# Four chained layers on one core: nine of twelve chunks of the expert layer split into fp32r parts, three of the low parts made by accumulating DMAs

## The chip, the core and the metric

The kernel runs on one core of a Trainium2 chip. The metric is the device time of one execution in microseconds (us). Before the change it was 252.56 us, the median of 3 runs (251.46 to 253.33).

## What is computed

Input x is 128 batches of 32 tokens, each with 128 features, and a condition vector per batch. Four layers each add to x:

```python
x = x + _L0_cond_ref(x, ...)   # gated linear recurrence over the 32 tokens of a batch
x = x + _L1_cond_ref(x, ...)   # mixture of experts
x = x + _L2_cond_ref(x, ...)   # (x * y/sqrt(D)) @ weight, scaled per batch and output
x = x + _L3_cond_ref(x, ...)   # x @ (base + xa @ xb.T) with a rank-8 part per batch
```

The expert layer is where the change works:

```python
for e in range(N_SHARED):                      # 2 shared experts, 256 hidden each
    h = silu(x @ s_w1[e].T) * (x @ s_w3[e].T)
    shared_out = shared_out + h @ s_w2[e].T
s = sigmoid(router_in @ W_router.T)            # top 2 of 8 by s + bias
for e in range(N_EXPERTS):                     # 8 experts, 128 hidden each
    h = gelu(x @ r_w1[e].T)
    routed_out = routed_out + h @ r_w2[e].T * gates_full[:, e:e+1]
out = (shared_out / N_SHARED + routed_out) / (N_SHARED + TOP_K)
```

All data are float32.

## The kernel before

Features lie on the 128 partitions and the 4096 tokens on the free axis. They are worked in five tiles of 512, 1024, 1024, 1024 and 512 tokens (`TILES`, t = 0 to 4). The three of 1024 are called wide here.

**Chunks.** The hidden units of the expert layer are 12 chunks of 128 (`NK`): k = 0 to 3 are the shared experts, k = 4 to 11 the routed ones. For each tile TensorE runs `for k in range(NK)`. `fill(t, k)` makes the up-product z into one of three PSUM buffers (`pair`), for k < 4 also the side-product g. ScalarE's `activate` writes silu or gelu of it to `act[k % 4]`. VectorE's `multiply` (L659) multiplies `act` by g, or for k >= 4 by the gate row of the expert (L666). `collect(t, k - 3)` (L907) then adds a chunk's down-product to the PSUM buffer `acc`: a chunk is collected three fills after its own, and the last three of a tile after the first fill of the next one.

**Two kinds of product.** `whole_product` (L850) multiplies float32 operands as they are. `split_product` (L841) multiplies parts: a value is a high part rounded to fp32r plus a low part, and hi*hi, lo*hi and hi*lo are three matmuls per 512 columns. The fills of tiles 1 to 4 are split. Of the collects, chunks k = 6 to 10 of tiles 1 to 4 are split (`SPLIT`), the others whole. For a split chunk ScalarE makes the high part (`round_hidden`, L410, cast at L417) right after the next chunk's `activate`, and VectorE makes the low part by a subtraction (`split_hidden`, L672, at L677) after the next chunk's `multiply`. Both parts have three slots (`LAG`), so a slot is written again only after the chunk three splits earlier is collected.

**Beside the chunks.** While tile t is in its chunks, the recurrence of tile t + 1 (VectorE scans, ScalarE logarithm and exponential), its routing, the projections of tile t + 2, and the last two layers of tile t - 1 are interleaved at chunk numbers written by hand: at `MOD_AT` = 4, `RANK_AT` = 6 and `LAST_AT` = 8 TensorE runs the products of the last two layers, at `SIGMOID_AT` = 9 `logits` and two projections. Each engine runs its own program in this order and waits on semaphores.

**Input of the next tile.** VectorE adds the scanned hidden state to x (`first_residual`, L589, after `multiply` 7). ScalarE then rounds the sum (`round_input`, L425, at k = 8), VectorE makes its low part at k = 9, and `logits` reads the sum.

**Gate rows.** The gates of a tile go to DRAM and come back as eight rows, each broadcast to all partitions (L300, SyncE's queue). Eight buffers hold them, and all eight loads of a tile are issued in one go.

**Weights.** ScalarE rounds 640 columns of the down-weights (`wd_hi`, L500, in tile 0 at k = 10), and VectorE subtracts them to get `wd_lo` (L766, in tile 1).

**Residuals.** The sums after layers 1 to 3 of a tile go to separate buffers x2, x3 and y in `post`, and y goes out from there. GpSimd, after the constants, only writes the seeds of the recurrence.

Of the kernel before, what the change touches and what calls it, by code (L numbers as in the profile page):

```python
# [56 lines left out]
for _t in range(NT):  # L57
    for _k in range(NK):
# [22 lines left out]
def build(nc, xT, w0, w1, w2, w3, cond, condT, wr, vec, rbias, outT, gates_dram):  # L81
    with ExitStack() as ctx:
# [19 lines left out]
        wd_hi = sb("wd_hi", [P, len(SPLIT) * P], F32R)  # L102
        wd_lo = sb("wd_lo", [P, len(SPLIT) * P], F32R)
# [8 lines left out]
        post = sb("post", [P, 3 * T])  # L112
# [5 lines left out]
        g_rows = sb("g_rows", [P, 6, T])  # L118
# [95 lines left out]
        hid_hi, hid_lo = sem("hid_hi"), sem("hid_lo")  # L214
        x0_rounded, x0_split = sem("x0_rounded"), sem("x0_split")
# [47 lines left out]
        def split_count(t, k):  # L263

            return (t - 1) * len(SPLIT) + SPLIT.index(k) + 1

        def split_before(t, k):

            c = split_count(t, k) - LAG - 1
            return (c // len(SPLIT) + 1, SPLIT[c % len(SPLIT)]) if c >= 0 else None  # L270

# [3 lines left out]
        def _(sp):  # L275
# [10 lines left out]
            for t in range(2, NT):  # L286
                sp.dma_start(tile(X, t), tile(xT, t)).then_inc(x_in[t], 16)

            for t in range(NT):
# [5 lines left out]
                for e in range(NE):  # L295
                    if t > 0:
                        sp.wait_ge(gated, (t - 1) * NE + e + 1)
                    elif e >= 6:
                        wait_filled(sp, ("xa", "xb")[e - 6])
                    sp.dma_start(gate_rows[e][:, 0:n], at[e * n:(e + 1) * n].partition_broadcast(P)).then_inc(  # L300
                        gates_in[e], 16)
                if t > 0:
                    wait_drained(sp, f"last{t - 1}")
                    sp.dma_start(tile(outT, t - 1), y[:, 0:TILES[t - 1][1]]).then_inc(y_out, 16)
            for h, c in END_PIECES:
                sp.wait_ge(end_y, h + 1)
                sp.dma_start(tile(outT, END)[:, c], y[:, c]).then_inc(y_out, 16)
# [3 lines left out]
        def _(pool):  # L311
# [43 lines left out]
            for t in range(2, NT):  # L355
                pool.wait_ge(init_scan, t)
                seed(t)

        @block.scalar
        def _(a):  # L360
# [39 lines left out]
            def activate(t, k):  # L400
# [3 lines left out]
                if old[0] >= 1 and old[1] in SPLIT:  # L404
                    a.wait_ge(hid_lo, split_count(*old))
# [19 lines left out]
            def round_input(t):  # L425
                a.wait_ge(x1_ready, t + 1)
# [675 lines left out]
```

## Time and profile before

| | before |
|---|---|
| median of 3 runs | 252.56 us (251.46 to 253.33) |
| profiled execution: its time | 251.57 us |
| profiled execution: span from first to last instruction | 249.6 us |
| mean granted TensorE clock | 0.979 of 2.4 GHz |
| instructions | 2593 |

The profile is of one execution, so its 251.57 us is the time that its rows add up to: a span of 249.6 us and 2 us around it. Busy time of an engine is the time in which an instruction of it ran; matmuls are pipelined, so the start-to-start distance of TensorE's instructions says more than their busy time. The chain of waits follows the last instruction back, at each step to what released it.

### The profile page before, as it was taken

What the parts mean: (1) busy time and instruction counts of PE and PEld (TensorE: products, weight loads), DVE (VectorE), ACT (ScalarE), POOL (GpSimd) and SP (SyncE); (2) the same over time, 40 slices, a digit from 0 to 9 for tenths busy, and PEclk for the clock granted to TensorE, in tenths of its full rate; (3) what the DMA queues carried; (4) which work ended last, traced back from release to release, by engine and by line L of the source; (5) the groups of instructions that cost most, each with busy time, mean ns of one, the idle gap of its engine ahead of it and who ended that gap; (6) DMA issues with size and microseconds to landing.
All of it is one profiled execution on the core that took longest, in us unless ns stands there. A gap on an engine that the chain in (4) does not pass through costs nothing.

```text
span 249.6 us, 2593 instructions
## 1 busy us (share of the span) xinstructions
PE 238.0 (95%) x863; PEld 152.8 (61%) x863; DVE 197.7 (79%) x293; ACT 143.5 (57%) x179; POOL 10.7 (4%) x36
## 2 busy tenths in 40 slices
PE   7739999999999999999999999999999999999985
PEld 2325366765675658886755668877565588655643
DVE  2796899779999898799997949988668669847373
ACT  2948549989443476795513558855333498244421
POOL 7700000000000000000000000000000000000000
PEclk9965999999999999999999999999999999999999
DMA  6970072000069101000691010003940020081021
GB/s 181 395 311 0 4 255 83 2 0 0 8 219 402 51 0 42 3 1 0 213 408 60 0 57 27 3 0 106 402 171 0 4 84 0 3 282 54 3 84 42
DMA packets 9164, 24.69 MB, mean 99 GB/s; under 512 B 1344, under 2 KB 2368, under 8 KB 9024
## 3 DMA queue, kind: packets, MB, share of 16 engines
q1 hardware_dynamic: 8832, 24.26, 26.2%
q10 hardware_dynamic: 288, 0.27, 0.3%
q8 instruction: 7, 0.11, 0.2%
q0 software_dynamic: 32, 0.00, 0.1%
q14 instruction: 5, 0.04, 0.0%
HBM read 22.31 MB, written 2.23 MB: 98 GB/s over the span
## 4 chain that ended last, share of the span: by engine, by line
PE 85%; DVE 10%; ACT 2%; issue 2%; DVEq 0%; ACTq 0%
PE pair L846 32%; PE acc L852 19%; PE pair L852 12%; PE acc L846 9%; PE pair L942 5%; PE pair L874 3%; PE pair L967 1%; PE acc L972 1%; DVE act L669 1%; DVE act L666 1%; DVE h_lo L677 1%; PE pair L1052 1%; ACT L449 1%; DVE g_rows L566 1%; DVE Sb L543 0%
## 5 line engine op out<-in xcount | busy, mean ns | idle before, releaser
L408 ACT ACTIVATE act<-pair 128x1024 f32<-128x1024 f32 (+1 forms) x60 | 51.7, 861 | 71.6 <-PE pair L846 67.8
L852 PE MATMUL acc<-act,wd_sb 128*128 128x512 f32 x122 | 58.5, 592 | 0.0
L846 PE MATMUL pair<-xs_hi,w_hi 128*128 128x512 f32 x112 | 48.9, 506 | 0.7 <-DVE w_lo L604 0.5
L666 DVE TENSOR_TENSOR act<-act,g_rows 128x1024 f32<-128x1024 f32 (+1 forms) x30 | 30.2, 1008 | 22.0 <-ACT act L408 21.6
L846 PE MATMUL pair<-xs_hi,w_lo 128*128 128x512 f32 x112 | 36.1, 392 | 0.0
L846 PE MATMUL pair<-xs_lo,w_hi 128*128 128x512 f32 x112 | 36.0, 391 | 0.0
L852 PEld LDWEIGHTS acc<-act,wd_sb 128*128 128x128 f32 x122 | 23.0, 189 | 17.7 <-issue 14.9
L846 PEld LDWEIGHTS pair<-xs_hi,w_hi 128*128 128x128 f32 x112 | 20.5, 189 | 17.5 <-issue 13.3
L846 PEld LDWEIGHTS pair<-xs_hi,w_lo 128*128 128x128 f32 x112 | 21.0, 188 | 6.2 <-issue 1.9
L846 PEld LDWEIGHTS pair<-xs_lo,w_hi 128*128 128x128 f32 x112 | 21.0, 188 | 4.8
L669 DVE SCALAR_TENSOR_TENSOR act<-pair,act 128x1024 f32<-128x1024 f32 (+1 forms) x20 | 20.0, 1001 | 4.4 <-PE pair L846 3.0
L677 DVE TENSOR_TENSOR h_lo<-act,h_hi 128x1024 fp32r<-128x1024 f32 (+1 forms) x20 | 21.7, 1085 | 0.0
L417 ACT CAST h_hi<-act 128x1024 fp32r<-128x1024 f32 (+1 forms) x20 | 18.6, 932 | 0.2 <-DVE act L666 0.2
L852 PE MATMUL pair<-X,post 128*128 128x512 f32 x32 | 17.5, 658 | 0.0
L852 PE MATMUL pair<-post,w_sb 128*128 128x512 f32 x28 | 13.3, 592 | 0.0
L666 DVE TENSOR_TENSOR act<-act,w_sb 128x1024 f32<-128x1024 f32 (+1 forms) x10 | 10.1, 1007 | 3.9 <-ACT act L408 3.7
L846 PE MATMUL acc<-h_lo,wd_hi 128*128 128x512 f32 x35 | 11.4, 394 | 0.1
L846 PE MATMUL acc<-h_hi,wd_hi 128*128 128x512 f32 x35 | 11.3, 392 | 0.0
L846 PE MATMUL acc<-h_hi,wd_lo 128*128 128x512 f32 x35 | 11.2, 390 | 0.0
L852 PE MATMUL pair<-X,w_sb 128*128 128x512 f32 x18 | 9.5, 669 | 1.4 <-DMA X<-xT 1.3
L874 PE MATMUL pair<-wr_sb,X 128*128 128x8 f32 x64 | 8.6, 268 | 1.1 <-DVE X L593 1.1
L852 PEld LDWEIGHTS pair<-post,w_sb 128*128 128x128 f32 x28 | 5.3, 190 | 6.3 <-issue 6.2
(167 smaller groups left out, 329.3 us busy)
## 6 DMA issues: line engine op xcount, KB each, us to landing
g_rows<-gates_dram SPq DMA_DIRECT2D x18, 512.0 KB, 6.1
g_rows<-gates_dram SPq DMA_DIRECT2D x12, 256.0 KB, 4.4
w_sb<-gates_dram SPq DMA_DIRECT2D x6, 512.0 KB, 9.0
X<-xT SPq DMA_DIRECT2D x3, 512.0 KB, 10.3
outT<-post SPq DMA_DIRECT2D x3, 512.0 KB, 2.6
w_sb<-w SPq DMA_DIRECT2D x1, 1088.0 KB, 9.5
post<-w SPq DMA_DIRECT2D x2, 512.0 KB, 6.0
w_sb<-gates_dram SPq DMA_DIRECT2D x4, 256.0 KB, 4.6
```

The lines of the kernel that those rows point to most:

```text
L408: nc.scalar.activation(act[:, k % 4, 0:n], ps[:, 0:n], ACT.Silu if k < NS else ACT.Gelu).then_inc(read, 1)
L417: nc.scalar.copy(h_hi[:, i, 0:n], act[:, k % 4, 0:n]).then_inc(hid_hi, 1)
L449: a.preload_act_table_set("natural_log_exp_and_others")
L566: nc.vector.tensor_tensor_scan(l.Sum, l.fp, l.seeds, 0.0, ALU.mult, ALU.add).then_inc(init_scan, 1)
L666: nc.vector.tensor_tensor(h, h, gate_rows[e][:, 0:n], ALU.mult).then_inc(gated, 1)
L669: nc.vector.scalar_tensor_tensor(out=h, in0=ps[:, 0:n], scalar=0.5, in1=h, op0=ALU.mult, op1=ALU.mult).then_inc(read, 1)
L677: nc.vector.tensor_tensor(h_lo[:, i, 0:n], act[:, k % 4, 0:n], h_hi[:, i, 0:n].bitcast(F32), ALU.subtract).then_inc(hid_lo, 1)
L846: mm = nc.tensor.matmul(ps[:, c], w, x[:, c], start=first and w is w_hi and x is x_hi, stop=last and x is x_lo)
L852: mm = nc.tensor.matmul(ps[:, c], w, x[:, c], start=first, stop=last)
L874: mm = nc.tensor.matmul(ps[:, i * NE:(i + 1) * NE], X[:, (t0 + i) * P:(t0 + i + 1) * P], wr_sb[:, 0:NE], start=False, stop=(i == r.nt - 1))
L942: mm = nc.tensor.matmul(ps[:, c], w[:, g * P:(g + 1) * P], x[:, c], start=first, stop=last)
L967: mm = nc.tensor.matmul(ps[:, r * B:(r + 1) * B], w3_sb[:, c:c + P], hT[:, :], start=True, stop=True)
```

## The change

1. **More split chunks.** In wide tiles the split chunks go from 6 to 10 (five) to 2 to 10 (nine), in the last tile from five to six (5 to 10). `wd_hi` and `wd_lo` cover all 12 chunks.
2. **Low parts by DMA.** In wide tiles the low parts of chunks 3, 7 and 8 are made otherwise: ScalarE writes -high (a copy times -1 into `h_lo`) behind the high part, and a DMA on GpSimd's queue adds `act` to it in place (an accumulating DMA between two SBUF buffers, 512 KB). TensorE's third term, and the `activate` that reuses that `act` buffer, wait for the DMA. `wd_lo` is made in the same way.
3. **First residual by DMA.** For tiles 2 to 4, VectorE's addition (L593) is gone. An accumulating DMA on GpSimd's queue adds the hidden state to x.
4. **Gate rows.** Seven buffers in rotation in place of eight. The load of expert e's row waits until expert e - 3 is multiplied, and the first three of a tile until the tile before is through.
5. **Residuals in place.** x2, x3 and y are written over the tile's columns of X, and the output leaves from there. The columns of tile 3 are loaded later, since XB (tile 0's generated factor) lies there first.

```diff
+AHEAD = 3
-SPLIT = (6, 7, 8, 9, 10)
+BY_DMA = ((),) + ((3, 7, 8),) * 3 + ((),)
+BY_DVE = ((),) + ((2, 4, 5, 6, 9, 10),) * 3 + ((5, 6, 7, 8, 9, 10),)
+SPLITS = [sorted(BY_DMA[t] + BY_DVE[t]) for t in range(len(TILES))]
...
+        def wait_x1(eng, t):
+            if t < 2:
+                eng.wait_ge(x1_ready, t + 1)
+            else:
+                eng.wait_ge(h_added, 16 * (t - 1))
+        def wait_low_part(eng, t, k):
+            if k in BY_DMA[t]:
+                eng.wait_ge(hid_added[BY_DMA[t].index(k)], 16 * t)
+            else:
+                eng.wait_ge(hid_lo, count_of(BY_DVE, t, k))
...
         @block.sync
...
-                    if t > 0:
-                        sp.wait_ge(gated, (t - 1) * NE + e + 1)
...
+                    row = t * NE + e
+                    if e >= AHEAD:
+                        sp.wait_ge(gated, row - AHEAD + 1)
+                    elif t > 0:
+                        sp.wait_ge(gated, t * NE)
...
         @block.gpsimd
...
-            for t in range(2, NT):
-                pool.wait_ge(init_scan, t)
-                seed(t)
+            def add_hidden(t):
+                pool.wait_ge(x_initial, t + 1)
+                pool.wait_ge(hidden, t + 1)
+                pool.dma_start(tile(X, t), layer0[t].F, accum_op=ALU.add).then_inc(h_added, 16)
+            def add_hidden_chunk(t, k):
+                n = TILES[t][1]
+                pool.wait_ge(hid_neg, count_of(BY_DMA, t, k))
+                pool.dma_start(h_lo[:, (split_count(t, k) - 1) % LAG, 0:n], act[:, k % 4, 0:n],
+                               accum_op=ALU.add).then_inc(hid_added[BY_DMA[t].index(k)], 16)
+            pool.wait_ge(wd_rounded, 2)
+            pool.dma_start(wd_lo[:, :], wd_sb[:, :], accum_op=ALU.add).then_inc(wd_split, 16)
+            for t in range(1, NT):
+                if t + 1 < NT:
+                    pool.wait_ge(init_scan, t + 1)
+                    seed(t + 1)
+                for k in range(NK):
+                    if k in BY_DMA[t]:
+                        add_hidden_chunk(t, k)
+                    if k == 5 and t + 1 < NT:
+                        add_hidden(t + 1)
...
         @block.scalar
...
                 nc.scalar.copy(h_hi[:, i, 0:n], act[:, k % 4, 0:n]).then_inc(hid_hi, 1)
+                if k in BY_DMA[t]:
+                    nc.scalar.mul(h_lo[:, i, 0:n], act[:, k % 4, 0:n], -1.0).then_inc(hid_neg, 1)
...
-                a.wait_ge(x1_ready, t + 1)
+                wait_x1(a, t)
...
                         if k == 10:
                             a.wait_ge(wd_in, 16)
-                            nc.scalar.copy(wd_hi[:, :], wd_sb[:, c]).then_inc(wd_rounded, 1)
+                            nc.scalar.copy(wd_hi[:, :], wd_sb[:, :]).then_inc(wd_rounded, 1)
+                            nc.scalar.mul(wd_lo[:, :], wd_sb[:, :], -1.0).then_inc(wd_rounded, 1)
...
         @block.vector
...
-                    if t > 0 and k - 1 in SPLIT:
+                    if k - 1 in BY_DVE[t]:
                         split_hidden(t, k - 1)
...
-                        if k == 7:
+                        if k == 7 and t == 0:
                             first_residual(t + 1)
...
             def collect(t, k, half=None):
...
-                if t == 0 or k not in SPLIT:
+                if k not in SPLITS[t]:
...
                     mm = split_product(acc, wd_hi[:, w], wd_lo[:, w], h_hi[:, i, :], h_lo[:, i, :], n, first, last,
-                                       before_lo=lambda: pe.wait_ge(hid_lo, count))
+                                       before_lo=lambda: wait_low_part(pe, t, k))
```

The chunk numbers `MOD_AT`, `LAST_AT`, `SIGMOID_AT` and the like become tables per tile with the same numbers in them.

Three places show how instructions stand. The first is ScalarE in tile 2, from the activation of chunk 3 to that of chunk 7. Before (`act<-pair` is `activate`, `x_hi` the projection input):

```order
L408 ACTIVATE act<-pair 128x1024 [waits chunk_done,pair_filled1]
L476 ACT_TABLE_LOAD
L408 ACTIVATE act<-pair 128x1024 [waits chunk_done,pair_filled0]
L408 ACTIVATE act<-pair 128x1024 [waits chunk_done,pair_filled2]
L408 ACTIVATE act<-pair 128x1024 [waits chunk_done,pair_filled0]
L423 CAST x_hi<-X 128x512 [waits pair_filled1,x_in4]
L408 ACTIVATE act<-pair 128x1024 [waits chunk_done,pair_filled2]
```

Now, with the high parts of chunks 2 to 5 and the negated high part of chunk 3:

```order
L465 ACTIVATE act<-pair 128x1024 [waits chunk_done,pair_filled1]
L478 CAST h_hi<-act 128x1024 [waits chunk_done,pair_drained0]
L541 ACT_TABLE_LOAD
L465 ACTIVATE act<-pair 128x1024 [waits chunk_done,pair_filled0]
L478 CAST h_hi<-act 128x1024 [waits chunk_done,pair_drained2]
L480 ACTIVATE h_lo<-act 128x1024
L465 ACTIVATE act<-pair 128x1024 [waits chunk_done,pair_filled2]
L478 CAST h_hi<-act 128x1024 [waits chunk_done,gated]
L465 ACTIVATE act<-pair 128x1024 [waits hid_lo,pair_filled0]
L478 CAST h_hi<-act 128x1024 [waits chunk_done,gated]
L486 CAST x_hi<-X 128x512 [waits pair_filled1,x_in4]
L465 ACTIVATE act<-pair 128x1024 [waits hid_added0,pair_filled2]
```

Five passes over 128x1024 are new in this stretch, and the activation of chunk 7 waits for the DMA of chunk 3. The second place is VectorE in tile 2 from the multiply of chunk 6 to the low part of the next input (xs_lo). Before:

```order
L666 TENSOR_TENSOR act<-act,g_rows 128x1024 [waits gates_in2,pair_drained0]
L587 SCALAR_TENSOR_TENSOR Fb<-mask_H,Cb 128x1024 [waits weighed]
L717 TENSOR_TENSOR post<-pair,own 128x1024 [waits pair_filled1,y_out]
L666 TENSOR_TENSOR act<-act,g_rows 128x1024 [waits gates_in3,pair_drained2]
L677 TENSOR_TENSOR h_lo<-act,h_hi 128x1024 [waits hid_hi]
L593 TENSOR_TENSOR X<-X,Fb 128x1024 [waits x_initial,hidden]
L666 TENSOR_TENSOR act<-act,g_rows 128x1024 [waits gates_in4,pair_drained0]
L677 TENSOR_TENSOR h_lo<-act,h_hi 128x1024 [waits hid_hi]
L683 TENSOR_TENSOR x_lo<-X,x_hi 128x512 [waits x0_rounded]
L666 TENSOR_TENSOR act<-act,g_rows 128x1024 [waits gates_in5,pair_drained2]
L677 TENSOR_TENSOR h_lo<-act,h_hi 128x1024 [waits hid_hi]
L598 TENSOR_TENSOR xs_lo<-X,xs_hi 128x1024 [waits x1_hi]
```

Now:

```order
L731 TENSOR_TENSOR act<-act,g_rows 128x1024 [waits gates_in2,pair_drained0]
L742 TENSOR_TENSOR h_lo<-act,h_hi 128x1024 [waits hid_hi]
L652 SCALAR_TENSOR_TENSOR Fb<-mask_H,Cb 128x1024 [waits weighed]
L782 TENSOR_TENSOR post<-pair,own 128x1024 [waits pair_filled1]
L731 TENSOR_TENSOR act<-act,w_sb 128x1024 [waits gates_in3,pair_drained2]
L742 TENSOR_TENSOR h_lo<-act,h_hi 128x1024 [waits hid_hi]
L731 TENSOR_TENSOR act<-act,w_sb 128x1024 [waits gates_in4,pair_drained0]
L748 TENSOR_TENSOR x_lo<-X,x_hi 128x512 [waits x0_rounded]
L731 TENSOR_TENSOR act<-act,g_rows 128x1024 [waits gates_in5,pair_drained2]
L663 TENSOR_TENSOR xs_lo<-X,xs_hi 128x1024 [waits x1_hi]
```

The low parts of chunks 7 and 8 and the first residual have left this stretch, and that of chunk 5 has come in ahead of the scan. The third place is the end of GpSimd's program. Before, behind the constants (condT_sb holds the seeds' values):

```order
L347 MEMSET own 128x512
L349 AFFINE_SELECT own<-own 128x512
L352 AFFINE_SELECT own<-own 128x512
L329 COPY seeds<-condT_sb 128x32 x2
L329 COPY seeds<-condT_sb 128x16
```

Now, from the weights' DMA to the last of tile 2:

```order
L405 DMA wd_lo<-wd_sb 128x1536 [waits wd_rounded]
L366 COPY seeds<-condT_sb 128x32 [waits init_scan]
L401 DMA h_lo<-act 128x1024 [waits hid_neg]
L396 DMA X<-Fb 128x1024 [waits hidden,x_initial]
L401 DMA h_lo<-act 128x1024 [waits hid_neg] x2
L366 COPY seeds<-condT_sb 128x32 [waits init_scan]
L401 DMA h_lo<-act 128x1024 [waits hid_neg]
L396 DMA X<-Fb 128x1024 [waits hidden,x_initial]
L401 DMA h_lo<-act 128x1024 [waits hid_neg] x2
```

Per wide tile, GpSimd now issues four DMAs in the order chunk 3, hidden state, chunk 7, chunk 8, each behind its wait.

## Rows read from the trace of the kernel before

**Rows 1.** The page: busy time and share by engine; GB/s in 40 slices.
```profile
PE 238.0 (95%) x863; PEld 152.8 (61%) x863; DVE 197.7 (79%) x293; ACT 143.5 (57%) x179; POOL 10.7 (4%) x36
...
GB/s 181 395 311 0 4 255 83 2 0 0 8 219 402 51 0 42 3 1 0 213 408 60 0 57 27 3 0 106 402 171 0 4 84 0 3 282 54 3 84 42
```

**Rows 2.** Stages: length, busy PE, PEld, DVE, ACT, POOL; clock, DMA share, GB/s.
```profile
57.30:107.06 49.76, 49.45 (x189) 33.89 (x190) 45.15 (x59) 30.09 (x32) 0.25 (x1) 1.00 0.24 91
107.06:159.15 52.09, 52.09 (x200) 35.65 (x199) 45.63 (x57) 30.71 (x33) 0.21 (x1) 1.00 0.24 92
159.15:208.25 49.10, 49.10 (x183) 33.07 (x182) 36.32 (x54) 26.91 (x29) 0.00 (x0) 1.00 0.25 98
208.25:235.70 27.45, 27.45 (x92) 16.79 (x91) 19.50 (x32) 11.38 (x17) 0.00 (x0) 1.00 0.23 78
```

**Rows 3.** Chain of waits in order of time: start, length, what.
```profile
81.06 1.39 PE pair L846 x6
...
130.87 1.72 PE acc L852 x4
132.58 1.39 PE pair L846 x6
...
184.62 1.39 PE pair L846 x6
...
205.69 1.36 PE pair L846 x6
207.05 1.36 PE acc L846 x6
...
209.77 2.75 PE acc L846 x12
```

**Rows 4.** ScalarE in order of time: start, length, instruction, [idle before].
```profile
54.93 0.71 ACT L500 CAST wd_hi<-wd_sb 128x640 fp32r<-128x640 f32 x1
...
58.96 1.06 ACT L382 ACTIVATE Sb<-Sb 128x1024 f32<-128x1024 f32 x1
...
75.42 1.02 ACT L408 ACTIVATE act<-pair 128x1024 f32<-128x1024 f32 x1 [2.13 <-PE pair L846]
...
89.55 1.02 ACT L408 ACTIVATE act<-pair 128x1024 f32<-128x1024 f32 x1 [1.15 <-PE pair L846]
90.47 1.04 ACT L417 CAST h_hi<-act 128x1024 fp32r<-128x1024 f32 x1
91.41 1.05 ACT L429 CAST xs_hi<-X 128x1024 fp32r<-128x1024 f32 x1
...
126.11 1.02 ACT L408 ACTIVATE act<-pair 128x1024 f32<-128x1024 f32 x1 [2.14 <-PE pair L846]
...
178.14 1.02 ACT L408 ACTIVATE act<-pair 128x1024 f32<-128x1024 f32 x1 [2.14 <-PE pair L846]
...
200.49 1.03 ACT L408 ACTIVATE act<-pair 128x1024 f32<-128x1024 f32 x1 [0.37 <-PE pair L846]
```

**Rows 5.** VectorE in order of time, the same columns.
```profile
62.62 1.22 DVE L556 TENSOR_TENSOR fp<-Fb,Sb 128x1024 f32<-128x1024 f32 x1
...
84.68 2.28 DVE L587 TENSOR_TENSOR_SCAN Fb<-mask_H,Cb 128x1024 f32<-128x1024 f32 x1
...
89.78 1.22 DVE L593 TENSOR_TENSOR X<-X,Fb 128x1024 f32<-128x1024 f32 x1
...
127.43 1.22 DVE L666 TENSOR_TENSOR act<-act,g_rows 128x1024 f32<-128x1024 f32 x1
...
210.52 1.22 DVE L677 TENSOR_TENSOR h_lo<-act,h_hi 128x1024 fp32r<-128x1024 f32 x1
```

**Rows 6.** DMA issues: names, queue, count, KB each, median us to landing.
```profile
g_rows<-gates_dram SPq DMA_DIRECT2D x18, 512.0 KB, 6.1
...
w_sb<-gates_dram SPq DMA_DIRECT2D x6, 512.0 KB, 9.0
...
outT<-post SPq DMA_DIRECT2D x3, 512.0 KB, 2.6
```

**Rows 7.** GpSimd in order of time, its only DMA: start, time to issue.
```profile
1.30 0.67 POOL L312 DMA_DIRECT2D rb_sb<-rbias  x1 [0.78 <-POOLq L1094]
```

**Rows 8.** SyncE in order of time, a store of 512 KB: start, time to issue.
```profile
148.11 0.34 SPq L304 DMA_DIRECT2D outT<-post  x1
```

More of the change, by code:

```diff
@@ L145, in build @@
         blank = Cb[:, 0:BANK // 2].bitcast(BF16)
-        x2, x3, um = (post[:, i * T:(i + 1) * T] for i in range(3))
-        xm, y = x3, um
+        xm, um = (post[:, i * T:(i + 1) * T] for i in range(2))
         w1_raw = post[:, 0:SPLIT_BLOCKS * P]
-        XB = um
-        gate_rows = [g_rows[:, e, :] for e in range(6)] + [w3_sb[:, P + i * T:P + (i + 1) * T] for i in range(2)]
-        assert B * RANK == T and SPLIT_BLOCKS * P <= 2 * T
+        XB = X[:, TILES[LATE][0]:TILES[LATE][0] + T]
+        gate_rows = [g_rows[:, e, :] for e in range(5)] + [w3_sb[:, P + i * T:P + (i + 1) * T] for i in range(2)]
+        ROWS = len(gate_rows)
+        assert AHEAD <= ROWS
+        assert B * RANK == T and SPLIT_BLOCKS * P <= 2 * T == 2 * TILES[LATE][1]
         class Layer0:
@@ L214, in build @@
         hid_hi, hid_lo = sem("hid_hi"), sem("hid_lo")
+        hid_neg = sem("hid_neg")
+        hid_added = [sem(f"hid_added{i}") for i in range(max(map(len, BY_DMA)))]
+        h_added = sem("h_added")
         x0_rounded, x0_split = sem("x0_rounded"), sem("x0_split")
@@ L263, in split_count, with count_of @@
         def split_count(t, k):
[L265 to L270, printed above, removed]
+            return SPLIT_LIST.index((t, k)) + 1
+        def count_of(table, t, k):
+            return sum(len(chunks) for chunks in table[:t]) + table[t].index(k) + 1
+        def wait_x1(eng, t):
[8 more added lines that the diff above has]
+                eng.wait_ge(hid_lo, count_of(BY_DVE, t, k))
         block = ctx.enter_context(nc.Block())
@@ L286, in _ @@
             for t in range(2, NT):
-                sp.dma_start(tile(X, t), tile(xT, t)).then_inc(x_in[t], 16)
+                if t != LATE:
+                    sp.dma_start(tile(X, t), tile(xT, t)).then_inc(x_in[t], 16)
             for t in range(NT):
@@ L445, in output @@
                 ps, read = wait_filled(a, f"last{t}")
-                nc.scalar.copy(y[:, 0:n], ps[:, 0:n]).then_inc(read, 1)
+                nc.scalar.copy(tile(X, t), ps[:, 0:n]).then_inc(read, 1)
             gates(0)
@@ L504, in _ @@
                         output(t - 1)
-                    if k == SIGMOID_AT and t + 1 < NT:
+                    if k == SIGMOID_AT[t] and t + 1 < NT:
                         a.preload_act_table_set("sigmoid_and_others")
@@ L513, in _ @@
                 a.wait_ge(end_last, h + 1)
-                nc.scalar.copy(y[:, c], ps[:, at(h)]).then_inc(end_y, 1)
+                nc.scalar.copy(tile(X, END)[:, c], ps[:, at(h)]).then_inc(end_y, 1)
         @block.vector
@@ L690, in second_residual @@
                     wait_filled(v, f"last{t - 1}")
-                nc.vector.scalar_tensor_tensor(out=x2[:, 0:n], in0=acc[:, 0:n], scalar=0.25, in1=tile(X, t),
+                nc.vector.scalar_tensor_tensor(out=tile(X, t), in0=acc[:, 0:n], scalar=0.25, in1=tile(X, t),
                                                op0=ALU.mult, op1=ALU.add).then_inc(x2_ready, 1)
@@ L714, in mask_rank @@
                 else:
-                    v.wait_ge(y_out, 16 * t)
+                    wait_filled(v, f"last{t - 1}")
                 ps, read = wait_filled(v, f"rank{t}")
@@ L755, in _ @@
                 for k in range(NK):
-                    if t > 0 and k == MOD_AT + 1:
+                    if t > 0 and k == MOD_AT[t] + 1:
                         third_residual(t - 1)
@@ L950, in rank_products @@
                 pe.wait_ge(x3_ready, t + 1)
-                grouped(ps, XA, x3, c0, n).then_inc(full, 1)
+                grouped(ps, XA, tile(X, t), c0, n).then_inc(full, 1)
             def last_products(t):
@@ L958, in last_products @@
                     wait_drained(pe, "xbT")
-                whole_product(ps, w2_sb[:, P:2 * P], x3, n, last=False)
+                whole_product(ps, w2_sb[:, P:2 * P], tile(X, t), n, last=False)
                 wait_drained(pe, f"rank{t}")
@@ L1037, in _ @@
                             project(t + 2, 1)
-                    if k == SIGMOID_AT + 1 and t + 2 < NT:
+                    if k == SIGMOID_AT[t] + 1 and t + 2 < NT:
                         project(t + 2, 2)
```

126 lines of the change are left out of this document (67 added, 59 removed).

## Prediction

> **What bounds the kernel now.** I read the shares of the page first [rows 1]: TensorE is busy for 95% of the span, VectorE for 79%, ScalarE for 57%. A share is a mean over unlike stages, so the stages come next [rows 2]. In the three wide tiles and the last one TensorE is busy for all of 52.09, 49.10 and 27.45 us, and for 49.45 of 49.76 us in tile 1, at a granted clock of 1.00, that is 2.4 GHz. Its records overlap, so being busy proves less than it seems. The chain of waits does prove it: through these stages it is TensorE's products end to end [rows 3]. So TensorE's work sets the time from 57 to 236 us, and a product made shorter there shortens the kernel, unless TensorE then starts to wait. VectorE is next: 45.15 and 45.63 us busy in tiles 1 and 2 [rows 2], so some 4.6 and 6.5 us are free, and less in stretches. ScalarE has 19.7 to 22.2 us free in a wide tile.
>
> **Part 1, the products.** In the chain a whole collect takes 1.72 us and the split fill behind it 1.39 us; a split fill and a split collect in a row take 1.36 us each [rows 3]. A chunk that goes from whole to split saves 1.72 + 1.39 - 2 x 1.36 = 0.39 us. Four chunks in each of three wide tiles: 12 x 0.39 = 4.68 us. The one new chunk of the last tile has half the columns: 0.19 us. Sum: 4.87 us, all on the path.
>
> **Part 2, passes of ScalarE and VectorE.** A wide tile gains four rounding passes and three negating ones on ScalarE. From `activate` 89.55 to the end of xs_hi at 92.46 three passes take 2.91 us [rows 4], about 1 us each, so 7 us go into 19.7 us of free time or more. VectorE makes six low parts instead of five (+1.22 us) and loses the first residual (-1.22 us; both [rows 5]): nothing in sum, but the work moves from chunks 7 to 9 to chunks 2 to 6. VectorE caught up there before the change with little idle time; the low parts are due three fills later, so I cost them at nothing. If that cover were gone, each would hold a collect by up to 1.22 us. In tile 0 ScalarE rounds 1536 columns instead of 640 and negates them: 640 take 0.71 us and 1024 take 1.05 us [rows 4], which by a straight line gives 1.50 us for 1536, so 3.0 - 0.71 = 2.3 us more. The reciprocal for the next tile, ready at 60.02 us (58.96 + 1.06 [rows 4]), then comes at 62.3 us; VectorE takes it at 62.62 us [rows 5]. That fits with 0.3 us to spare: nothing, at worst 0.5 us.
>
> **Part 3, the accumulating DMAs.** No DMA of this kind is in the trace, and on it everything hangs. Call L the time from the end of the negating pass to the semaphore. First, how much time it has. The negated part ends 2.91 us after its `activate` (two passes behind it). TensorE needs the low part at the third term of the collect, two thirds of 1.36 = 0.91 us after the collect's start.
> - Chunk 3 is negated behind `activate` 4, which starts at 75.42, 126.11 and 178.14 us in tiles 1 to 3 [rows 4]. Its collect follows fill 6, which ends at 82.45, 133.97 and 186.01 us [rows 3], less 0.39 us because collect 2 is now split. That leaves 82.97 - 78.33 = 4.64 us, 134.49 - 129.02 = 5.47 us, and 186.53 - 181.05 = 5.48 us.
> - Chunk 8 is negated behind `activate` 9. In tile 3, which has no projections behind it, this is at 200.49 us [rows 4], and collect 8 starts at 207.05 us [rows 3]: 207.96 - 203.40 = 4.56 us. In tiles 1 and 2 two or more projections lie between, and chunk 7 has the last products or the projections in between: I count over 7 us for these five.
>
> So four waits can cost something: together 4 L - 20.15 us once L is over 5.5 us.
>
> Now L. The nearest row is the store of 512 KB out of SBUF, landed 2.6 us after its issue [rows 6]. GpSimd's issue takes 0.67 us [rows 7] against 0.34 us for SyncE's [rows 8]: +0.33 us. The add reads a second 512 KB; at 408 GB/s, about the best slice of the page [rows 1], that is 1.28 us. Estimate from these rows: 4.2 us. Chunk 3 shares the engines with a gate row: in tile 2 `multiply` 4 ends at 128.65 us [rows 5] and releases one load of 512 KB, just before the DMA starts at 129.0 us. Sharing costs up to another 1.28 us, L up to 5.5 us. I take 5.0 us for chunk 3 and 4.2 us for chunk 8: one wait of 5.0 - 4.64 = 0.36 us in tile 1, none elsewhere. The bounds: 2.6 us from below (no work can be taken from a plain store), and 9.0 us from above, the median of the loads queued last of eight [rows 6].
>
> The Trainium skill, page "DMA: Bandwidth & Descriptors", section "Anatomy of one DMA — SWDGE (gpsimd) path", puts a DMA of GpSimd at about 2.0 us plus its bytes at 436 GB/s; and "Collectives: The Full Stack", section "The bandwidth ceiling", says that an add in the DMA needs two source reads. Together that is an estimate of 4.4 us for this DMA, and by it no wait is left and the sum is 0.36 us better; the row of the plain store (2.6 us) lies below the 3.2 us which that formula has for a copy.
>
> **Part 4, the rest.** The hidden state: before, the scan ended at 86.96 us and the residual at 91.00 us [rows 5], and xs_hi came at 91.41 us. With 0.85 us more of VectorE work ahead of the scan and 4.2 us of DMA it lands at 92.0 us, so ScalarE is about 0.6 us late into chunk 9 while TensorE is earlier. The negation of chunk 8 puts one more pass of about 1 us between `activate` 9 and the routing scores, and on that chain hang the low parts of chunks 9 and 10; in tile 3 that of chunk 10 ends at 211.74 us [rows 5], 0.3 us before TensorE reads it (209.77 + 1.36 + 0.91 = 212.04 us [rows 3]). So at each of the three seams between tiles 0 to 1.05 us is lost; I take 0.4 us, because the low part of chunk 8 itself no longer lies on VectorE there: 1.2 us. Gate rows: a row is now asked for three multiplies ahead, 8 us or more in a wide tile, alone rather than as one of eight; a row took 6.1 us in the bunch [rows 6]. Nothing, and in the last tile, with half the size, at most a few tenths each. Residuals in place and the later load of tile 3: the same passes and products; nothing. GpSimd's queue is in the order in which its waits come due, and no engine waits for what stands behind a blocked one.
>
> **Sum.** -4.87 + 0.36 + 1.2 = -3.3 us. Against the profiled execution's 251.57 us that is 248.3 us. That execution lies 0.99 us below the median of the runs, 252.56 us; from the mean of the four, 252.2 us, the sum gives **248.9 us**, which I forecast. About 1% (2.5 us) is what a measurement of this kernel can tell from no change.
>
> **Rivals.**
> - *A, the DMAs land late (slower).* Place: the third term of collect 3 in each wide tile and of collect 8 in tile 3. Price: 4 L - 20.15 us. It eats the 3.67 us left of the gain at L = 6.0 us and is 1% slower from L = 6.6 us. At L = 7.5 us, midway between the rows of 6.1 and 9.0 us, it is 9.85 us: 252.2 - 3.67 + 9.85 = 258.4 us. For it: loads of this size took 6.1 us and more [rows 6]. Against: those were queued behind others, and the lone store took 2.6 us.
> - *B, ScalarE and VectorE take the gain back (no change).* Each seam costs the full 1.05 us and each early low part holds TensorE for a few tenths: 252.2 - 4.87 + 3.15 + 0.36 = 250.8 us. For it: VectorE's 45 us in tiles 1 and 2, in one nearly gapless run. Against: the chunks that are new lie where due times are long.
> - *C, VectorE holds up GpSimd's descriptors (no change).* If each DMA's issue waits for a VectorE pass of 1.22 us, L is 6.2 us at chunk 3 and 5.4 us at chunk 8: waits of 1.58, 0.75, 0.74 and 0.86 us, in place of 0.36: 248.9 + 3.6 = 252.5 us. Nothing in this trace speaks for it. The Trainium skill, "SBUF — State Buffer", section "Who interferes with whom", states such a lock for VectorE's two-port copies and casts, and says that an operation on two tensors shares only the read side, so by that page this case is the unlikely one; no run here shows it.
>
> **How the numbers follow.** Forecast 0.57, A 0.18, B 0.18, C 0.07. The lower end is the sum without any wait or seam, 251.57 - 4.87 = 246.7 us, with little chance below; the upper end goes into A until about one in eight is left out, L = 6.8 us: 255.6 us. The likeliest case alone spans 247 to 250.5 us. Faster by over 1% (below 250.0 us): most of the forecast, 0.55. Slower by over 1% (above 255.1 us): most of A, 0.17. Within: 0.28.
>
> **What would show it.** Right: collects 2 to 5 of wide tiles at 1.36 us in the chain, wide tiles of about 48.5, 51 and 48 us, an accumulating DMA of 4 to 5.5 us to landing, ScalarE busy about 7 us more per wide tile. Wrong: TensorE idle at the third term of chunk 3 or 8 with a DMA as the releaser; or TensorE waiting for VectorE at tile starts; or ScalarE waiting long at xs_hi.

## The result, and the profile after

The changed kernel takes 256.24 us (the median of four executions), the kernel before, run beside it, 252.81 us (251.46 to 253.33): a ratio of 1.015 [1.0111, 1.0188], slower by 1.5%. One of the four, of 474.65 us, is far from all others and is left out of the ratio; the other three took 255.42, 255.85 and 256.63 us. The forecast was 248.9 us, faster; the median lies 0.6 us above the upper end of the range, 255.6 us. It went the way of rival A, with a cost on top that no step had counted.

The first view is the page of the changed kernel: busy time and share by engine, then the granted clock in 40 slices, then the chain's shares by line and the row of the accumulating DMAs among the DMA issues.

```profile
PE 236.6 (93%) x888; PEld 158.5 (63%) x888; DVE 198.3 (78%) x293; ACT 165.8 (65%) x202; POOL 22.4 (9%) x49
...
PEclk9975999999999889999999999999999999999999
...
PE pair L905 28%; PE acc L905 12%; PE pair L911 11%; PE acc L911 9%; DMA h_lo<-act 7%; PE pair L1002 4%; PE pair L933 3%; PE pair L1027 1%; PE acc L1032 1%; ACT h_lo L480 1%; ACT h_hi L478 1%; DVE act L731 1%; DVE act L734 1%; ACT act L465 1%; DVE h_lo L742 1%
...
h_lo<-act POOLq DMA_DIRECT2D x9, 512.0 KB, 5.4
```

TensorE is busy for 1.4 us less [rows 1], not for the 4.9 us that the products save, and the span is 3.7 us longer: 253.3 us against 249.6. A transfer, `h_lo<-act`, now holds 7% of a chain that in these stages was TensorE's products [rows 3], and there is a dip of the clock in the 14th and 15th slice that the steps of the prediction did not have.

The stages say where. The columns are those of [rows 2]; the bounds are the starts of the same fills as there.

```profile
57.60:110.22 52.62, 49.91 (x197) 36.42 (x198) 44.40 (x58) 38.31 (x41) 5.70 (x7) 0.97 0.53 141
110.22:163.54 53.32, 50.96 (x208) 36.97 (x207) 45.77 (x57) 37.39 (x40) 3.58 (x5) 1.00 0.47 129
163.54:212.04 48.50, 48.20 (x191) 34.38 (x190) 36.84 (x54) 33.20 (x36) 3.38 (x4) 1.00 0.49 137
212.04:239.31 27.27, 27.27 (x93) 17.00 (x92) 20.14 (x33) 12.17 (x19) 0.00 (x0) 1.00 0.24 78
```

Tile 1 is 2.86 us longer than before and tile 2 is 1.23 us longer; tile 3 is 0.60 us shorter and tile 4 0.18 us shorter. So tile 3 did about what was forecast (48.5 against 48 us), and tiles 1 and 2 (forecast 48.5 and 51 us) lost it all. The chain of waits in these two tiles, in order of time (start, length, what):

```profile
77.62 1.07 ACT h_lo L480
78.69 0.29 issue
78.98 6.68 DMA h_lo<-act
...
85.71 0.73 PE acc L905 x2
...
131.12 1.07 ACT h_lo L480
132.19 0.29 issue
132.48 7.49 DMA h_lo<-act
...
140.01 0.73 PE acc L905 x2
...
143.84 1.36 PE acc L905 x6
...
206.93 4.50 DMA h_lo<-act
```

Each piece of 6.68 and 7.49 us is chunk 3's accumulating DMA. The negating pass ends at 78.69 and 132.19 us; the low part has landed 6.97 and 7.78 us later. In tile 3 the same DMA took 5.2 us, and chunk 8's, the last row, 4.50 us. On TensorE, in order of time, the idle time stands before the third term of that collect:

```profile
85.71 0.73 PE L905 MATMUL acc<-h_lo,wd_hi 128*128 128x512 f32 x2 [2.39 <-DMA h_lo<-act]
...
91.47 0.61 PE L905 MATMUL pair<-xs_hi,w_hi 128*128 128x512 f32 x2
...
140.01 0.73 PE L905 MATMUL acc<-h_lo,wd_hi 128*128 128x512 f32 x2 [2.36 <-DMA h_lo<-act]
...
211.46 0.73 PE L905 MATMUL acc<-h_lo,wd_hi 128*128 128x512 f32 x2 [0.28 <-DMA h_lo<-act]
```

This is the sign that the prediction had named as "wrong". The row at 91.47 us is the fill behind collect 5, from which the price of the clock is worked out further down. Behind the first of these waits the clock falls as well (windows of the changed kernel; the clock is the third figure from the end):

```profile
82.00:85.70 3.70, 1.32 (x6) 0.75 (x4) 3.70 (x4) 2.90 (x3) 0.00 (x0) 1.00 1.00 266
85.70:88.00 2.30, 2.29 (x6) 1.53 (x7) 2.30 (x2) 0.00 (x0) 0.00 (x0) 0.80 0.77 264
88.00:91.00 3.00, 3.00 (x9) 2.35 (x8) 0.71 (x2) 1.04 (x2) 0.84 (x1) 0.58 0.34 66
...
140.00:143.00 3.00, 2.98 (x10) 1.81 (x11) 3.00 (x2) 0.00 (x0) 0.00 (x0) 1.00 0.69 221
```

TensorE was idle for 2.39 us. Then it worked without idle time, and the windows show 0.80 and 0.58 of full speed, mixtures of its 2.4 and 1.2 GHz levels: in windows of a quarter of a microsecond the clock is 1.00 until 87.0 us, 0.50 from 87.25 to 90.5 us and 1.00 again after that. Behind the equally long wait of tile 2 the last row shows 1.00.

What moved beside chunk 3's DMA is in the DMA view of the stretch in tile 1 (packets and MB in all; then by queue: packets, MB, share of the engines; then the issues, with the median time to landing):

```profile
DMA packets 403, 1.49 MB, mean 223 GB/s; under 512 B 39, under 2 KB 39, under 8 KB 403
...
q1 hardware_dynamic: 259, 0.97, 41.6%
q0 software_dynamic: 144, 0.52, 39.5%
...
w_sb<-gates_dram SPq DMA_DIRECT2D x2, 512.0 KB, 4.0
g_rows<-gates_dram SPq DMA_DIRECT2D x1, 512.0 KB, 4.2
h_lo<-act POOLq DMA_DIRECT2D x1, 512.0 KB, 6.7
```

The accumulating DMA's 0.52 MB ran beside 0.97 MB of gate rows. In tile 2 it ran beside 0.77 MB, in tile 3 beside 0.57 MB.

### The profile page after: what moved, and what is told of

Same layout as the page of the kernel before. It is cut to its first block, busy times and chain, and to the rows that moved or that the text cites. A ratio compares the mean times of both kernels' runs of the same rounds, so it can differ in the third digit from the quotient of the medians.

```text
span 253.3 us, 2707 instructions
## 1 busy us (share of the span) xinstructions
PE 236.6 (93%) x888; PEld 158.5 (63%) x888; DVE 198.3 (78%) x293; ACT 165.8 (65%) x202; POOL 22.4 (9%) x49
## 4 chain that ended last, share of the span: by engine, by line
PE 72%; DVE 10%; DMA 7%; issue 5%; ACT 5%; POOL 0%; DVEq 0%; ACTq 0%; POOLq 0%
PE pair L905 28%; PE acc L905 12%; PE pair L911 11%; PE acc L911 9%; DMA h_lo<-act 7%; PE pair L1002 4%; PE pair L933 3%; PE pair L1027 1%; PE acc L1032 1%; ACT h_lo L480 1%; ACT h_hi L478 1%; DVE act L731 1%; DVE act L734 1%; ACT act L465 1%; DVE h_lo L742 1%
## 5 line engine op out<-in xcount | busy, mean ns | idle before, releaser
L911 PE MATMUL acc<-act,wd_sb 128*128 128x512 f32 x72 | 34.9, 592 | 0.0
L478 ACT CAST h_hi<-act 128x1024 fp32r<-128x1024 f32 (+1 forms) x33 | 31.7, 962 | 0.6 <-DVE act L734 0.4
L905 PE MATMUL acc<-h_lo,wd_hi 128*128 128x512 f32 x60 | 19.6, 400 | 5.1 <-DMA h_lo<-act 5.0
L911 PEld LDWEIGHTS acc<-act,wd_sb 128*128 128x128 f32 x72 | 13.6, 189 | 10.9 <-issue 9.1
L905 PE MATMUL acc<-h_hi,wd_hi 128*128 128x512 f32 x60 | 19.5, 398 | 0.0
L905 PE MATMUL acc<-h_hi,wd_lo 128*128 128x512 f32 x60 | 19.0, 390 | 0.0
L911 PE MATMUL pair<-X,w_sb 128*128 128x512 f32 x32 | 16.7, 651 | 1.5 <-DMA X<-xT 1.5
L401 POOL DMA_DIRECT2D h_lo<-act x9 | 7.6, 843 | 108.9 <-ACT h_lo L480 108.9
L905 PEld LDWEIGHTS acc<-h_lo,wd_hi 128*128 128x128 f32 x60 | 10.9, 188 | 9.4 <-DMA h_lo<-act 6.7
L905 PEld LDWEIGHTS acc<-h_hi,wd_hi 128*128 128x128 f32 x60 | 11.5, 192 | 2.7 <-issue 0.2
```

The costliest lines, as they stand in the source:

```text
L401: pool.dma_start(h_lo[:, (split_count(t, k) - 1) % LAG, 0:n], act[:, k % 4, 0:n], accum_op=ALU.add).then_inc(hid_added[BY_DMA[t].index(k)] ...
L905: mm = nc.tensor.matmul(ps[:, c], w, x[:, c], start=first and w is w_hi and x is x_hi, stop=last and x is x_lo)
L911: mm = nc.tensor.matmul(ps[:, c], w, x[:, c], start=first, stop=last)
```

## The experiments

The theory after the result: chunk 3's DMA is late, because of what moves beside it (theory A, then S). The rivals: the early low parts cost ScalarE and VectorE as much as they give (B), or such a DMA is that long by itself (N). Every edit is against the changed kernel.

**Chunk 3 whole.**

```
-BY_DMA = ((),) + ((3, 7, 8),) * 3 + ((),)
+BY_DMA = ((),) + ((7, 8),) * 3 + ((),)
```

> Edit: chunk 3 of the wide tiles is not split at all (chunks 7 and 8 keep their DMAs, all else as changed). Theory A (the DMA of chunk 3 lands 2.4 us late in tiles 1 and 2, and TensorE's clock falls after the wait in tile 1): three chunks go back from split to whole, 3 x 0.39 = +1.2 us, the waits of 2.4 + 2.4 + 0.3 us and about 1.9 us of slow clock go: 256.0 - 7.0 + 1.2 = 250.2 us. Theory B (the loss lies in the passes added to ScalarE and VectorE, in the rotation of gate rows or in the residuals by DMA): 255 to 257 us.

Measured: 250.37 us, ratio to before 0.9924 [0.9896, 0.9951]. Without chunk 3's DMA the kernel is faster than before, and in tile 1 there is no wait for a low part and no dip of the clock (1.00 from 79 to 95 us). So all of the loss hangs on three of the twelve new split chunks.

**Chunk 3's low part by VectorE.**

```
-BY_DMA = ((),) + ((3, 7, 8),) * 3 + ((),)
-BY_DVE = ((),) + ((2, 4, 5, 6, 9, 10),) * 3 + ((5, 6, 7, 8, 9, 10),)
+BY_DMA = ((),) + ((7, 8),) * 3 + ((),)
+BY_DVE = ((),) + ((2, 3, 4, 5, 6, 9, 10),) * 3 + ((5, 6, 7, 8, 9, 10),)
```

> Edit: chunk 3 stays split, but its low part is made by VectorE's subtraction; chunks 7 and 8 keep their DMAs. Theory A: the waits and the slow clock go, the split stays: 256.0 - 7.0 = 249.0 us. Theory B in the form that VectorE is full in the front of a wide tile: each of three passes of 1.22 us comes out at a tile's end, 249.0 + 3.7 = 252.7 us or more.

Measured: 252.45 us, ratio 1.0008 [0.9989, 1.0027]: the rival's number. VectorE cannot make a seventh low part here for nothing; against the version with chunk 3 whole it costs 2.1 us. The chain of this kernel in tile 1 shows through what:

```profile
85.87 1.22 DVE h_lo L742
87.09 2.21 DVE Fb L652
...
89.84 5.53 DMA X<-Fb
```

The low part pushes the scan, the scan pushes the DMA that adds the hidden state, and the routing product waits for it, by 0.57 us. Behind that short wait the granted clock fell too; TensorE's row, and a window of this kernel:

```profile
95.42 1.95 PE L933 MATMUL pair<-wr_sb,X 128*128 128x8 f32 x16 [0.57 <-DMA X<-Fb]
```

```profile
98.00:101.00 3.00, 3.00 (x8) 2.32 (x8) 2.24 (x2) 2.98 (x3) 0.97 (x2) 0.50 1.01 255
```

Little of the 2.1 us is the clock's. The fill behind these products has to wait for ScalarE's pass over the routing scores in the version with chunk 3 whole; that pass ends at 101.27 us here (99.20 us there), and TensorE starts the fill at 101.65 us. At full clock it would have waited until about 101.3 us, so the low clock costs 0.4 us at most. Tile 2, where the clock stays at 1.00, loses 1.0 us in the same place.

**Rows seven ahead.**

```
-AHEAD = 3
+AHEAD = 7
```

> Edit: AHEAD 7 in place of 3, so that seven gate rows of a tile are loaded in one go and only the eighth waits for a multiply. If the DMA of chunk 3 is late because a gate row is loaded beside it: from the end of its negation it lands after about 5 us instead of 7.0 and 7.8 us, the waits shrink to 0.4 us or less, 249 to 250.5 us. If it is late by itself (two reads): 256 us as before. If the bunch of rows now runs into it: over 256 us.

Measured: 256.53 us, ratio 1.0188 [1.0137, 1.0239], and waits of 3.09 and 2.59 us. The edit failed its purpose: the bunch of rows, started at the head of the tile, ran into chunk 3's DMA. From 78 to 87 us this trace has more beside it than the changed kernel's, which has 1.42 MB on that queue in the same 9 us:

```profile
q1 hardware_dynamic: 466, 1.65, 53.8%
...
h_lo<-act POOLq DMA_DIRECT2D x1, 512.0 KB, 7.4
```

So it does not tell sharing from a long DMA; the run below does.

**A copy in place of the add.** The DMAs of chunks 3, 7 and 8 leave out the addition and only copy.

```
-                pool.dma_start(h_lo[:, (split_count(t, k) - 1) % LAG, 0:n], act[:, k % 4, 0:n],
-                               accum_op=ALU.add).then_inc(hid_added[BY_DMA[t].index(k)], 16)
+                pool.dma_start(h_lo[:, (split_count(t, k) - 1) % LAG, 0:n], act[:, k % 4, 0:n]).then_inc(hid_added[BY_DMA[t].index(k)], 16)
```

> Edit: the DMAs of chunks 3, 7 and 8 copy act into h_lo instead of adding it (leaves out the addition, so the low part of these chunks is act itself; the weights' and the hidden state's DMAs still add). If the second read makes the DMA slow: median landing about 4 us instead of 5.4, and 4.5 to 5.5 us at chunk 3 beside a gate row instead of 6.7 and 7.5: waits under 1 us in sum, 249 to 250.5 us. If the add costs nothing and the queue or the sharing does: landings and time as with the add, 256 us.

Measured: 250.09 us in its one execution, with one wait for these DMAs, of 1.50 us in tile 1. GpSimd's rows of the tile `h_lo` in this kernel (duration in ns: smallest, median, largest; first and last start), and its landings:

```profile
L401 POOL DMA_DIRECT2D h_lo<-act x9: 530/532/553, 78.5 to 201.7; - x9
...
DMA to landing us min/median/max: 2.9/4.6/6.9
```

The same two rows of the changed kernel:

```profile
L401 POOL DMA_DIRECT2D h_lo<-act x9: 834/841/852, 79.0 to 206.9; - x9
...
DMA to landing us min/median/max: 4.5/5.4/7.5
```

In the quiet place of tile 3 (chunk 8) the add costs 4.5 - 2.9 = 1.6 us, 0.3 us of it at the issue. Chunk 3's copies, with the gate rows still beside them, land after 5.8, 4.6 and 4.4 us in tiles 1 to 3. So without the add the neighbour alone brings one wait of 1.50 us, and most of the loss needs both.

**The fourth gate row later.** SyncE holds that load until chunk 3's DMA has landed.

```
+                    if e == 3 and 0 < t < NT - 1:
+                        sp.wait_ge(hid_added[0], 16 * t)
```

> The changed kernel, with the load of the fourth gate row of tiles 1 to 3 held until chunk 3's accumulating DMA has landed, so that nothing else moves beside it. Theory S (chunk 3's DMA is long because a 512 KB row load shares the DMA engines with it): from the end of the negation to the semaphore it takes about 4.8 us, as chunk 8's did in tile 3 without a neighbour, instead of 7.0 and 7.8; the waits of 2.4 us in tiles 1 and 2 shrink to under 0.4 each, the clock stays up behind them, and the time is 256.2 - 2.3 - 2.3 - 2 = about 249.5 us. Theory N (an accumulating DMA at that place is long by itself): the waits stay at 2.3 us each and the time within 1 us of 256.2.

Measured: 249.88 us (249.71 to 250.14), ratio 0.9911 [0.9881, 0.9941], 6.4 us below the changed kernel's median, with the same nine split chunks and the same arithmetic. The DMA view of the same stretch of tile 1 in this kernel:

```profile
DMA packets 144, 0.52 MB, mean 109 GB/s; under 512 B 16, under 2 KB 16, under 8 KB 144
...
q0 software_dynamic: 144, 0.52, 57.5%
...
h_lo<-act POOLq DMA_DIRECT2D x1, 512.0 KB, 4.5
```

Alone, the DMA lands in 4.5 us in tiles 1, 2 and 3, where it took 6.7, 7.5 and 5.2 us. TensorE waits 0.19 us for chunk 3 in tile 1, and the clock stays at 1.00 behind it:

```profile
83.28 0.73 PE L907 MATMUL acc<-h_lo,wd_hi 128*128 128x512 f32 x2 [0.19 <-DMA h_lo<-act]
...
87.44 0.62 PE L907 MATMUL pair<-xs_hi,w_hi 128*128 128x512 f32 x2
```

Theory S holds, N falls. Held back, the rows run into later DMAs: in tile 1 that of the hidden state takes 5.5 us (4.5 in the changed kernel) and chunk 7's takes 9.7 us (5.4). The page "DMA: Bandwidth & Descriptors" of the Trainium skill, section "Queues, rings and completion order", says that a DMA engine takes packets in turn from the queues that have work for it; these landing times agree with it, though they do not go by the bytes alone: the 0.77 MB of tile 2 cost 3.0 us, the 0.97 MB of tile 1 only 2.2 us.

**Hidden state by VectorE, chunk 3 whole.**

```
-BY_DMA = ((),) + ((3, 7, 8),) * 3 + ((),)
+BY_DMA = ((),) + ((7, 8),) * 3 + ((),)
...
-                    if k == 5 and t + 1 < NT:
-                        add_hidden(t + 1)
...
-                        if k == 7 and t == 0:
+                        if k == 7:
                             first_residual(t + 1)
```

> The version with chunk 3 whole, and the hidden state added by VectorE again, as in the kernel before, not by a DMA. Theory H (the late landing of that DMA, 5.5 us, keeps ScalarE from rounding the next tile's input and costs 1 to 1.8 us in the seams of tiles 1 and 2): the seams give it back, the time is 248.5 to 249.5 us. Theory V (VectorE has no room for 1.2 us more in a wide tile, as with chunk 3's low part on it): the sum is late on VectorE as it was in the DMA, and the time is 250.4 to 252 us.

Measured: 249.11 us (248.6 to 249.28), ratio 0.9876 [0.9845, 0.9908]: theory H. The chain of the version with the DMA (chunk 3 whole) around the end of tile 1:

```profile
84.93 2.30 DVE Fb L652
...
87.76 5.54 DMA X<-Fb
...
94.85 0.93 ACT act L465
```

and with VectorE's sum, where TensorE's products follow each other again:

```profile
91.56 1.39 PE pair L900 x6
92.95 1.38 PE acc L900 x6
...
94.50 1.74 PE pair L928 x16
96.24 4.20 PE pair L900 x18
```

A VectorE pass of 1.22 us had been replaced by a DMA of 4.5 to 5.5 us, on a path that had room for less.

**Chunk 8 of tile 3 whole.**

```
-BY_DMA = ((),) + ((3, 7, 8),) * 3 + ((),)
+BY_DMA = ((), (7, 8), (7, 8), (7,), ())
```

> The version with chunk 3 whole, and chunk 8 of tile 3 whole too, so that ScalarE has no rounding and no negation of chunk 8 there. Theory Q (these two passes hold up the scores and chunk 10's activation in the seam from tile 3 to 4, which came 1 us later than the product gained): the activation of chunk 10 of tile 3 comes about 0.6 us earlier against that version, after 0.39 us more of product, and the time is 249.4 to 250.2 us. Rival: the seam waits for something else, and the time is 250.37 + 0.39 = 250.8 us.

Measured: 249.98 us, ratio 0.9915 [0.9883, 0.9947]; in the range of theory Q, but too near to 250.37 us to tell. The trace says more. The activation of chunk 10 of tile 3 came 1.5 us earlier than with the chunk split (202.04 against 203.56 us), although this profile began 0.4 us later, so ScalarE's two passes did hold it up. But TensorE did not wait for it in either version: the activation of chunk 1 of tile 4 came 0.2 us later (212.99 against 212.83 us). What the split of chunk 8 costs in tile 3 is its DMA: with the chunk split TensorE waits 0.26 us for its low part there and takes 0.28 us to restart, 0.54 us for 0.39 us of product saved.

**The rest of the change alone.** Chunks 6 to 10 by VectorE in every tile but the first, as before.

```
-BY_DMA = ((),) + ((3, 7, 8),) * 3 + ((),)
-BY_DVE = ((),) + ((2, 4, 5, 6, 9, 10),) * 3 + ((5, 6, 7, 8, 9, 10),)
+BY_DMA = ((),) + ((),) * 3 + ((),)
+BY_DVE = ((),) + ((6, 7, 8, 9, 10),) * 3 + ((6, 7, 8, 9, 10),)
```

> All the rest of the change alone: chunks 6 to 10 split by VectorE as in the kernel before, no low part by DMA, but the gate rows at most three ahead, the hidden state by DMA, wd_lo by DMA, the residual sums in the tokens' place. If that rest costs nothing, as the prediction took it: 252.0 to 252.8 us, a ratio within 0.5% of 1. Rival: the late hidden state costs 1 us or more in the seams of tiles 1 and 2: 253.5 us or more.

Measured: 252.15 us, ratio 1.0012 [0.9986, 1.0037]. Gate rows, sums in place, wd_lo and the hidden state by DMA cost nothing, in sum, that these runs can tell, while VectorE has no early low parts.

**Both remedies.** All nine chunks split, the row held, and the hidden state by VectorE.

```
+                    if e == 3 and 0 < t < NT - 1:
+                        sp.wait_ge(hid_added[0], 16 * t)
...
-                    if k == 5 and t + 1 < NT:
-                        add_hidden(t + 1)
...
-                        if k == 7 and t == 0:
+                        if k == 7:
```

> The two remedies together: all nine chunks split as in the changed kernel, the fourth gate row of a wide tile held until chunk 3's DMA has landed, and the hidden state added by VectorE. If they are independent, the hidden state's 1.26 us (249.11 against 250.37) comes off 249.88: 248.6 us. Rival: with chunk 3's DMA in its place the low parts that VectorE makes behind it come later, the sum of 1.2 us on VectorE with them, and the time stays at 249.1 us or above.

Measured: 249.55 us (248.36 to 249.8), ratio 0.9871 [0.9839, 0.9904]. That is no measurable difference from the 249.11 us with chunk 3 whole and VectorE's sum. The profiled execution of this kernel starts tile 1 1.9 us later than that one's, before any part in which the two differ, so the medians do not rank the two. From there to the last `activate` it is 0.6 us shorter (169.68 against 170.26 us, from chunk 1 of tile 1 on).

**The DMA late, but alone.** To the version with the held row, in tile 1 only:

```
                 pool.wait_ge(hid_neg, count_of(BY_DMA, t, k))
+                if (t, k) == (1, 3):
+                    pool.wait_ge(x3_ready, 1)
```

> The version whose fourth gate row is held, and in tile 1 alone GpSimd issues chunk 3's DMA only when the summed residual of the tile before is done, about 2.4 us later. So nothing moves beside that DMA, and TensorE waits in the same place about as long as in the changed kernel (2.3 to 2.8 us). Theory C (the low clock behind that wait in the changed kernel came of the wait): the granted clock falls behind it again, and the time is 249.9 + 2.4 + 2 = about 254 us. Rival (it came of the traffic or by chance): the clock stays at 1.00 and the time is 252.3 us.

Measured: 253.72 us, ratio 1.0067 [1.0037, 1.0097]; theory C's number, 3.8 us above the version without the delay. TensorE's order of time, and one window of this kernel:

```profile
87.84 1.13 PE L909 MATMUL acc<-h_lo,wd_hi 128*128 128x512 f32 x2 [3.17 <-DMA h_lo<-act]
```

```profile
88.00:91.00 3.00, 3.00 (x6) 1.69 (x7) 1.72 (x2) 0.00 (x0) 0.85 (x1) 0.50 0.61 195
```

The DMA landed in 4.5 us, with nothing else moving until then (0.52 MB in all), so no traffic beside the wait was needed for the drop to 0.50 (1.2 GHz): it came with a wait put there. The wait came out at 3.17 us, longer than meant, which moves the rival's number to about 253 us; so it is the window, of the one profiled execution, that shows the low clock, and the time only agrees with it.

## Why the prediction was wrong

**Part 3 failed, in the size of L.** The place, the slack and the price were right. With the measured L the prediction's own slacks give the waits: 6.97 - 4.64 = 2.33, 7.78 - 5.47 = 2.31, 5.5 - 5.48 = 0 and 4.8 - 4.56 = 0.24 us; TensorE shows 2.39, 2.36, none, and 0.28 us. The forecast had 0.36 us in all. That tile 3 came out near its forecast is luck: 5.5 us met a slack of 5.48 us. L was 4.2 us for a lone DMA: it is 4.8 us (0.29 us to the issue and 4.5 us to landing), of which the add is 1.6 us and not 1.28. Worse was the neighbour. The step said "Sharing costs up to another 1.28 us", one row's bytes at 408 GB/s, and took 0.8 us of it. Measured: 2.2 and 3.0 us more than alone in tiles 1 and 2, 0.7 us in tile 3. Two things in it were wrong. The rate was that of plain loads in the page's best slice, while both together moved 223 GB/s here. And it counted one row where three loads were issued before the landing, in tiles 1 and 2 alike (the third of tile 2 just at the landing), since each further row is released by a multiply that comes while the DMA still runs. The step saw the first of these releases, and priced it too low.

Rival A had the mechanism, with L the same in all tiles and 258.4 us at 7.5 us. Its chance of 0.18 rested on "the lone store took 2.6 us", a row without an add and without a neighbour.

**A term was absent: what a wait costs behind itself.** From the end of the wait in tile 1 to the start of the fill behind collect 5 the changed kernel needs 91.47 - 85.71 = 5.76 us, the version with the held row 87.44 - 83.28 = 4.16 us for the same products: 1.60 us, for the low clock. The first two products behind a wait also take 0.73 us in the changed kernel, against 0.45 us in an unbroken run: 0.28 us at each of the four places. The sum with these terms: -4.87 of products as forecast, +5.03 of waits, +1.60 of clock, +1.12 of restarts, +0.30 at the start: +3.18 us. The last tile's end is 3.61 us later in the profiled executions; the 0.4 us left lie in the three wide tiles, 0.10 to 0.15 us in each, and are not explained. The medians are 3.4 us apart.

**Right: Part 1.** Chunk 4's collect stands at 1.36 us in the changed kernel's chain (143.84), where a whole one took 1.72 us [rows 3]. In tile 3 the gain counted at `activate` 9 is 1.17 us, that is 4 x 0.39 us less 0.3 us of short waits and restarts.

**Right: Part 2, within limits.** ScalarE has 8.2, 6.7 and 6.3 us more in the wide tiles (forecast 7), VectorE -0.75, +0.14 and +0.52 us [rows 2], and the larger passes of tile 0 cost nothing: tile 1 starts 0.3 us late, as tile 0 did. But VectorE's cover was thinner than "due three fills later" suggests, as the seventh low part showed (2.1 us): what was due was not the low part but the scan queued behind it.

**Part 4: absent while the waits stood, and larger once they were gone.** In the changed kernel TensorE, late already, waits for nothing in the seams of tiles 1 and 2, so of the 1.2 us taken nothing shows there. With the row held it waits for ScalarE's pass over the routing scores, at the end of tile 1 and of tile 2:

```profile
99.96 0.73 PE L907 MATMUL pair<-xs_hi,w_hi 128*128 128x512 f32 x2 [0.40 <-ACT route L451]
...
152.05 0.73 PE L907 MATMUL pair<-xs_hi,w_hi 128*128 128x512 f32 x2 [0.30 <-ACT route L451]
```

In tile 3 it waits 0.28 us for chunk 8's DMA, and nothing more. With 0.28 us of restart behind each of the three that is 1.8 us. The prediction put "0.6 us late into chunk 9" on the hidden state's DMA at 4.2 us; it takes 4.5 and 4.7 us there in the changed kernel, 5.5 and 4.9 us with chunk 3 whole, and giving it back to VectorE was worth 1.3 us with chunk 3 whole. Rows and sums in place cost nothing by themselves, as forecast; the rows' new place beside chunk 3 was the harm, and no step of Part 4 looked there.

**Rivals B and C.** B is what happened when VectorE took chunk 3 (252.45 us), not in the change itself. C did not: GpSimd's nine issues took 834 to 852 ns whether VectorE was busy without a gap (tile 1) or not. The issue itself was 0.17 us above the row taken for it [rows 7].

The estimate that went by the Trainium skill, 4.4 us ("DMA: Bandwidth & Descriptors", section "Anatomy of one DMA — SWDGE (gpsimd) path", with "Collectives: The Full Stack", section "The bandwidth ceiling"), agrees with the 4.5 us of a lone DMA; it holds nothing about a neighbour, and with the neighbour gone the loss went.

## What to carry to other kernels

A DMA that lies on a due date is priced with everything that may be in flight beside it, by the transfers' release points in the new order, not by its lone time; where the slack is about the lone time, hold the neighbour back, as one wait on SyncE did here for 6.4 us, and look at what the held transfer then meets. Moving a short pass from a busy engine to a DMA exchanges occupancy for latency (1.22 us for 4.5 to 5.5 us), and pays only where what waits for it has that much room. A wait on TensorE can cost more than its length: count its restart (0.28 us here), and a chance of a slow clock behind it (1.6 us here).

## What the runs showed of the hardware

An accumulating DMA of 512 KB inside SBUF took 4.5 us with nothing beside it (chunk 3 with the row held, tiles 1 to 3), and a plain copy 2.9 us. Chunk 3's took 5.2 to 7.5 us beside loads of gate rows in the changed kernel; the longest of all, chunk 7's, took up to 10.0 us in the version with chunk 3's low part on VectorE. The issue took 0.84 us on GpSimd, a plain copy's 0.53 us.

The clock behind a wait on TensorE is not settled by the wait's length. From tile 1 on, five waits of over 2 us stand in these traces: the clock fell behind 2.39 us (tile 1, changed kernel), 2.59 us (tile 2, rows seven ahead) and 3.17 us (tile 1, DMA late but alone), and it stayed at 1.00 behind 2.36 us (tile 2, changed kernel) and 3.09 us (tile 1, rows seven ahead). Nor is so long a wait needed: with chunk 3's low part on VectorE the clock was 0.50 from 98 to 101 us, behind a wait of 0.57 us and the 16 routing products; with chunk 3 whole the same products ran in that place without the wait, and the clock stayed at 1.00. In tile 0 every trace has a wait of 2.6 to 4.4 us near 16 us, and the clock is at 0.50 by 19 us. What decides stays open.
